# Two-layer perceiver on one core: where values, keys and rows of maxima stand in the steps of cross-attention

### What is the reference?

```python
# x: (4, 128, 128), ctx_1024: (4, 2048, 128), 16 heads of 8
qh, kh, vh = heads(norm(x) @ Wq + bq), heads(ctx @ Wk + bk), heads(ctx @ Wv + bv)
logits = einsum('bhsd,bhtd->bhst', qh, kh) / sqrt(8)       # layer 1: masked keys -> -inf
x = x + heads_back(softmax(logits) @ vh) @ Wo + bo
```

### What was edited?

Three things change. The tables of steps move: values from steps 6, 14, 22, 30 (those of the rows of maxima) to 4, 7, 8, 10, keys from 10, 17, 19, 26 to 12, 15, 16, 20, and in the first batch and beside the middle some pieces by a few steps. The parts of maxima are kept as float32 words whose upper halves are read as bf16, so each part is the truncation of what is left, and two instructions of five in `split_max` fall away. Rows of maxima of odd heads are copied by VectorE (`take_odd_rows`), those of even heads by ScalarE as before; PE waits for both.

```diff
--- before.py
+++ after.py
@@ -59,12 +59,12 @@
 MAXES_MORE = ((0, 2, 2, 2, 2), (2, 2))
 ROWS_AT = {6: 1, 14: 2, 22: 3, 30: 4}
 T_AT = (0, 2, 3, 4)
-V_AT = (6, 14, 22, 30)
-K_AT = (10, 17, 19, 26)
+V_AT = (4, 7, 8, 10)
+K_AT = (12, 15, 16, 20)
 ATTEND_AT = 5
 SUMS_AT = 2
 
-FIRST_AT = {("V", 0): (0, 3, 4, 5), ("M", 0): (7,), ("T", 2): (9, 10, 11, 12), ("K", 2): (13, 15, 16, 17), ("V", 1): (20, 22, 26, 30)}
+FIRST_AT = {("V", 0): (0, 3, 4, 5), ("M", 0): (7,), ("T", 2): (9, 10, 11, 12), ("K", 2): (13, 15, 16, 17), ("V", 1): (18, 20, 24, 26)}
 
 
 
@@ -170,14 +170,14 @@
 
 
 BESIDE = {
-    "PE": {(2, 9): "o_turn:00", (2, 11): "o_out:00", (3, 4): "a_turn:00", (3, 23): "a_qkv:00", (3, 27): "a_qkv:01",
-           (4, 5): "c_turn:01", (4, 8): "c_query:01", (4, 11): "c_stack:04", (4, 12): "c_stack:05", (4, 13): "c_stack:06",
-           (4, 15): "c_stack:07"},
-    "ACT": {(2, 9): "o_rows:00", (3, 4): "a_rows:00", (3, 24): "a_square:00", (3, 28): "a_square:01",
-            (4, 5): "c_rows:01", (4, 11): "c_take:04", (4, 12): "c_take:05", (4, 13): "c_take:06", (4, 15): "c_take:07"},
+    "PE": {(2, 9): "o_turn:00", (2, 11): "o_out:00", (3, 3): "a_turn:00", (3, 23): "a_qkv:00", (3, 27): "a_qkv:01",
+           (4, 5): "c_turn:01", (4, 9): "c_query:01", (4, 11): "c_stack:04", (4, 13): "c_stack:05", (4, 14): "c_stack:06",
+           (4, 17): "c_stack:07"},
+    "ACT": {(2, 9): "o_rows:00", (3, 3): "a_rows:00", (3, 24): "a_square:00", (3, 28): "a_square:01",
+            (4, 5): "c_rows:01", (4, 11): "c_take:04", (4, 13): "c_take:05", (4, 14): "c_take:06", (4, 17): "c_take:07"},
     "DVE": {(2, 11): "o_add:00", (2, 12): "a_stats:00", (3, 0): "a_apply:00", (3, 1): "a_once:00", (3, 23): "a_bias:00",
             (3, 27): "a_bias:01", (3, 28): "a_length:00", (3, 30): "a_length:01",
-            (4, 1): "c_stats:01", (4, 3): "c_apply:01", (4, 8): "c_split:01"},
+            (4, 1): "c_stats:01", (4, 3): "c_apply:01", (4, 9): "c_split:01"},
 }
 
 POOL_FIRST, POOL_NEXT, POOL_LAST, POOL_AFTER = "a_rstd:00", "a_res:00 a_values:00 a_values:01", "c_rstd:01", "c_qexp:02 c_qexp:03"
@@ -346,6 +346,10 @@
 
     ctx = ExitStack()
     with ctx:
+        def upper(parts):
+
+            return parts[:, :, :].bitcast(BF16).rearrange("p i (w half) -> p i w half", half=2)[:, :, :, 1]
+
         def sb(name, shape, dt=F32):
             return ctx.enter_context(nc.sbuf_tensor(name, shape, dt))
 
@@ -383,9 +387,7 @@
         sums = sb("sums", [P, QUADS, P])
         attn_tok = sb("attn_tok", [P, B, D])
         max_part = sb("max_part", [P, 2, CHUNKS, 2])
-        neg_max = sb("neg_max", [P, 4])
-        neg_rest = sb("neg_rest", [P, 4])
-        neg_split = sb("neg_split", [P, 4, 4], BF16)
+        neg_part = sb("neg_part", [P, 4, 4])
         rden = sb("rden", [P, H])
 
         wx = [{n: sb(f"wx{l}_{n}", [P, D]) for n in ("q", "k", "v", "o")} for l in range(2)]
@@ -841,6 +843,7 @@
                 pe.wait_ge(sem("v_ready"), 4 * (B + 1))
                 pe.wait_ge(sem("k_evacuated"), 4 * (B + 1))
                 pe.wait_ge(sem("max_rows_ready"), 4 * B)
+                pe.wait_ge(sem("max_rows_odd"), 4 * B)
                 pe.wait_ge(*done("a_bias", 0, 1))
                 pe.wait_ge(*done("a_rows", 0, 0))
                 keep_clock(0, KEEP["middle"])
@@ -848,6 +851,7 @@
                     work[kind](l, i)
                 for kind, l, i in MID_LAST:
                     pe.wait_ge(*done(RELEASED_BY[kind], l, i))
+                pe.wait_ge(sem("max_rows_odd"), 4 * B + 1)
 
             return work, between
 
@@ -1106,7 +1110,7 @@
 
             return spread(v.rearrange("p (a b) -> p a b", b=1), 2, n)
 
-        def dve_middle0(dve, link, attend, take_max):
+        def dve_middle0(dve, link, attend, take_max, take_odd_rows):
 
             def mean_and_var(src, g):
                 for b in pair(g):
@@ -1312,6 +1316,7 @@
                 dve.wait_ge(sem("rotl_ready"), 2)
                 for kind, l, i in MIDDLE["DVE"]:
                     work[kind](l, i)
+                take_odd_rows(B, 0)
 
             return work, between
 
@@ -1780,6 +1785,8 @@
 
                 for earlier in BEFORE[what]:
                     pe.wait_ge(*freed(earlier))
+                    if earlier[0] == "R":
+                        pe.wait_ge(sem("max_rows_odd"), 4 * earlier[1] + earlier[2] + 1)
 
             def turn_context(n, q):
 
@@ -1884,7 +1891,7 @@
                 pe.wait_ge(sem("neg_split_ready"), 4 * n + j + 1)
                 for i in range(4):
                     e, p = i % 2, i // 2
-                    last = pe.matmul(ps[head_rows(e, SPECIAL), bank_of(("R", n, j)), p * P:(p + 1) * P], neg_split[:, i, :],
+                    last = pe.matmul(ps[head_rows(e, SPECIAL), bank_of(("R", n, j)), p * P:(p + 1) * P], upper(neg_part)[:, i, :],
                                      ident_bf[:, :], start=True, stop=True)
                 last.then_inc(sem("r_psum"), 1)
 
@@ -1893,6 +1900,7 @@
                 s, j = STEPS * n + k, k // QSTEPS
                 if k % QSTEPS == 0 and e == 0:
                     pe.wait_ge(sem("max_rows_ready"), 4 * n + j + 1)
+                    pe.wait_ge(sem("max_rows_odd"), 4 * n + j + 1)
                 free_banks(("E", s, e))
                 for u in range(2):
                     t = 2 * (k % QSTEPS) + u
@@ -2090,10 +2098,9 @@
                     act.wait_ge(sem("q_exp_ready"), 2)
                 if n in (B, B + 2) and j < 2:
                     act.wait_ge(*done("c_qexp", 0, n - B + j))
-                for e in range(2):
-                    last = copy(q_exp[head_rows(e, SPECIAL), 2 * j:2 * j + 2, n % B, :],
-                                ps[head_rows(e, SPECIAL), bank_of(("R", n, j)), 0:2 * P].rearrange("r (p q) -> r p q", p=2))
-                last.then_inc(sem("max_rows_ready"), 1)
+                copy(q_exp[head_rows(0, SPECIAL), 2 * j:2 * j + 2, n % B, :],
+                     ps[head_rows(0, SPECIAL), bank_of(("R", n, j)), 0:2 * P].rearrange("r (p q) -> r p q", p=2))\
+                    .then_inc(sem("max_rows_ready"), 1)
 
             def exponentials(n, k, e, n0):
 
@@ -2216,6 +2223,17 @@
                                 ps[:, bank_of(("V", n, q)), :].rearrange("p (t h d) -> p t h d", t=4, h=H))\
                    .then_inc(sem("v_ready"), 1)
 
+            def take_odd_rows(n, j):
+
+                dve.wait_ge(sem("r_psum"), 4 * n + j + 1)
+                if n == 0 and j == 1:
+                    dve.wait_ge(sem("q_exp_ready"), 2)
+                if n in (B, B + 2) and j < 2:
+                    dve.wait_ge(*done("c_qexp", 0, n - B + j))
+                dve.tensor_copy(q_exp[head_rows(1, SPECIAL), 2 * j:2 * j + 2, n % B, :],
+                                ps[head_rows(1, SPECIAL), bank_of(("R", n, j)), 0:2 * P].rearrange("r (p q) -> r p q", p=2))\
+                    .then_inc(sem("max_rows_odd"), 1)
+
             def first_keys_rest(q):
 
                 cols = slice(q * BANK, (q + 1) * BANK)
@@ -2247,13 +2265,11 @@
 
                 dve.wait_ge(sem("max_taken"), STEPS * n + QSTEPS * (j + 1))
                 chunks = max_part[:, :, :, :].rearrange("p a c e -> p a e c")
-                dve.tensor_reduce(neg_max[:, :].rearrange("p (a e) -> p a e", a=2), chunks, AX.X, ALU.max, negate=True)
                 if n or j:
                     dve.wait_ge(sem("r_psum"), 4 * n + j)
-                link(dve.tensor_reduce(neg_split[:, :, 1].rearrange("p (a e) -> p a e", a=2), chunks, AX.X, ALU.max, negate=True))
-                dve.tensor_tensor(neg_rest[:, :], neg_max[:, :], neg_split[:, :, 1], ALU.subtract)
-                link(dve.tensor_tensor(neg_split[:, :, 2], neg_max[:, :], neg_split[:, :, 1], ALU.subtract))
-                dve.tensor_tensor(neg_split[:, :, 3], neg_rest[:, :], neg_split[:, :, 2], ALU.subtract)\
+                link(dve.tensor_reduce(neg_part[:, :, 1].rearrange("p (a e) -> p a e", a=2), chunks, AX.X, ALU.max, negate=True))
+                link(dve.tensor_tensor(neg_part[:, :, 2], neg_part[:, :, 1], upper(neg_part)[:, :, 1], ALU.subtract))
+                dve.tensor_tensor(neg_part[:, :, 3], neg_part[:, :, 2], upper(neg_part)[:, :, 2], ALU.subtract)\
                    .then_inc(sem("neg_split_ready"), 1)
 
             def attend(n):
@@ -2272,6 +2288,8 @@
                 for kind, b, i in aux_of(n, k):
                     if kind == "V":
                         take_values(b, i)
+                    elif kind == "R":
+                        take_odd_rows(b, i)
                     elif kind == "A":
                         attend(b)
                     elif kind == "M":
@@ -2304,6 +2322,8 @@
                     take_first_keys()
                     for m in range(MAXES_FIRST[0]):
                         take_max(0, m)
+                    dve.wait_ge(sem("q_exp_ready"), 1)
+                    take_odd_rows(0, 0)
                     dve.wait_ge(sem("mask_loaded"), loads["mask_loaded"])
```

(4 more changed lines are left out.)

### What did one profiled run look like?

One profiled execution on the slowest core, in us unless ns is written; L12 is line 12 of the kernel. 1 busy time (PEld: TensorE's weight loads), 2 busy tenths in 40 slices (PEclk: granted clock), 3 DMA queues, 4 the chain that ended last, 5 costly groups with the idle time before them and its releaser, 6 DMA issues.

```text
span 713.8 us, 20649 instructions
## 1 busy us (share of the span) xinstructions
PE 616.4 (86%) x8641; PEld 408.1 (57%) x8643; DVE 503.0 (70%) x787; ACT 468.8 (66%) x933; POOL 170.1 (24%) x210
## 2 busy tenths in 40 slices
PE   5988999978989998878688777998998999977997
PEld 3346566646666556555366545665666666644665
DVE  5748788868899824556875688888889999233432
ACT  3756778857788875765764646787887989812221
POOL 3262700510340541603500411132150000000000
PEclk9989999989999999899899998999999999978999
DMA  4646674427406516000000002405415324000000
GB/s 115 186 136 233 194 243 160 120 38 260 141 28 233 182 53 245 1 1 1 1 1 1 0 1 42 150 10 182 134 55 186 111 76 128 3 1 1 0 1 15
DMA packets 33240, 65.49 MB, mean 92 GB/s; under 512 B 11611, under 2 KB 19973, under 8 KB 31733
## 3 DMA queue, kind: packets, MB, share of 16 engines
q1 hardware_dynamic: 33148, 64.18, 28.7%
HBM read 42.18 MB, written 21.25 MB: 89 GB/s over the span
## 4 chain that ended last, share of the span: by engine, by line
PE 52%; DVE 24%; ACT 13%; issue 6%; DMA 1%; POOL 1%; SPq 1%; POOLq 0%; DVEq 0%; ACTq 0%
PE ps L1922 11%; DVE max_part L2241 10%; ACT probs L2104 7%; PE ps L1901 6%; PE ps L1843 4%; PE ps L1821 4%; PE ps L1809 4%; PE ps L905 2%; PE ps L906 2%; PE ps L912 2%; ACT kstack L1027 1%; DVE neg_rest L2254 1%; PE ps L805 1%; DMA k_once<-k_part 1%; PE ps L826 1%
## 5 line engine op out<-in xcount | busy, mean ns | idle before, releaser
L2241 DVE TENSOR_REDUCE max_part<-ps 128x2 f32<-128x1024 f32 x256 | 301.1, 1218 | 45.6 <-PE ps L1843 45.3
L2104 ACT ACTIVATE probs<-ps 128x512 f32<-128x512 f32 x512 | 276.8, 596 | 81.1 <-PE ps L1901 78.0
L1922 PE MATMUL ps<-probs,vones 128*9 128x128 f32 x4096 | 164.8, 278 | 9.3 <-issue 6.8
L1843 PE MATMUL ps<-kstack,q_both 52*128 52x512 bf16 x512 | 156.5, 393 | 10.7 <-DVE max_part L2241 5.6
L1901 PE MATMUL ps<-q_both,kstack 52*128 52x128 bf16 x2048 | 156.8, 221 | 2.1 <-DVE vones L2215 1.3
L1922 PEld LDWEIGHTS ps<-probs,vones 128*9 128x9 f32 x4096 | 88.4, 91 | 58.4 <-ACT probs L2104 27.4
L1901 PEld LDWEIGHTS ps<-q_both,kstack 52*128 52x128 bf16 x2048 | 109.4, 95 | 8.6 <-issue 5.0
L1843 PEld LDWEIGHTS ps<-kstack,q_both 52*128 52x128 bf16 x512 | 46.8, 95 | 69.1 <-issue 43.4
L2366 POOL CAST k_part<-k_rest 128x512 bf16<-128x512 f32 x28 | 17.1, 609 | 206.0 <-ACT k_rest L2083 205.3
L1821 PE MATMUL ps<-wx_v,ctxT 128*128 128x128 f32 x256 | 38.5, 295 | 5.0 <-DVE vones L2215 2.7
L1821 PEld LDWEIGHTS ps<-wx_v,ctxT 128*128 128x128 f32 x256 | 32.2, 197 | 10.2 <-ACT probs L2104 4.8
(11 more groups left out here) (266 smaller groups left out, 843.4 us busy)
## 6 DMA issues: line engine op xcount, KB each, us to landing
kstack<-k_twice SPq DMA_DIRECT2D x124, 128.0 KB, 2.7
k_twice<-k_part SPq DMA_DIRECT2D x16, 512.0 KB, 7.0
k_once<-k_part SPq DMA_DIRECT2D x16, 512.0 KB, 7.5
kstack<-k_once SPq DMA_DIRECT2D x124, 64.0 KB, 2.6
ctx_dram<-ctxT SPq DMA_DIRECT2D x4, 1024.0 KB, 5.3
ctxT<-ctx_dram SPq DMA_DIRECT2D x4, 1024.0 KB, 6.6
ctx_in<-in_ctx SPq DMA_DIRECT2D x3, 1024.0 KB, 5.2
ctx_in<-in_ctx SPq DMA_DIRECT2D x4, 256.0 KB, 3.7
```

Of the source, the lines that this page charges most:

```text
L1843: last = pe.matmul(ps[:, BANK_OF["X", n, m][e], :], q_max[head_rows(e, ROWS), p, n % B, :], kstack[head_rows(e, ROWS), n % 2, p, c * BANK: ...
L1922: last = pe.matmul(ps[32 * i:32 * i + VW, ACC, j * P:(j + 1) * P], vones[:, n % 2, t, 4 * j + i, :], probs[:, s % SLOTS, e, 2 * u + p, :], ...
L2104: act.activation(probs[:, s % SLOTS, e, :, :], ps[:, bank_of(("E", s, e)), :].rearrange("p (t q) -> p t q", t=4), ACT.Exp, scale=HD ** -0. ...
L2241: dve.tensor_reduce(max_part[:, m // CHUNKS % 2, m % CHUNKS, :], ps[:, lo:lo + 2, :], AX.X, ALU.max)\
```

### How fast was the old version?

| | us |
|---|---|
| median of 3 runs | 714.06 (711.51 to 715.01) |
| the profiled execution | 715.62 |
| its span | 713.8 |
| PE busy | 616.4 (86%) |
| VectorE (DVE) busy | 503.0 (70%) |
| ScalarE (ACT) busy | 468.8 (66%) |
| GpSimd (POOL) busy | 170.1 (24%) |

### What was predicted before the run?

The prediction took cross-attention's engines to run close to each other, with VectorE setting the pace in the last batches. It summed 3 us of added VectorE work - 5 - 3 = -5 us to 709 us, range 698 to 722.

### Did it help?

New time over old: 1.0077, so slower.

| | us |
|---|---|
| before, median of 20 runs | 712.44 (703.45 to 719.61) |
| changed kernel, median of 20 runs | 717.11 (709.97 to 722.53) |
| ratio, changed to before | 1.0077 (95% interval 1.0047 to 1.0107) |

The change makes the kernel slower by 0.8%, about 5.5 us. The two profiled executions say the opposite (715.62 us before, 711.3 us after), because single executions of either kernel lie up to 9 us from the median and these two fell on either side.

The account below looks back on a forecast made before the run.

Parts of the forecast that it names:

- 12 us for the 32 copies: Cross-attention, VectorE: 32 added copies of odd heads' rows, about 0.38 us each going by ScalarE's 370 ns, 12 us of work.
- 6 us of a shorter split: Split, per quarter: one 170 ns reduction and one subtraction removed, overlapping, about 0.2 us of the chain, 32 times, 6 us.
- the credit for moving values and keys: Cross-attention: 5 us back from PE's waits for parts of maxima and 3 us from PE and ScalarE resuming sooner.
- 5 us for splits that GpSimd no longer delays: Keys at steps 12 to 20: GpSimd's subtractions meet fewer maxima chains, 5 of PE's 8.2 us of waits come back.
- 3 us for values that no longer stand behind the rows: Values leave the rows' step: PE and ScalarE resume 0.1 us sooner in each of some 28 places, 3 us.
- let 3 of its 6 us through: Of about 6 us net work added to VectorE, 3 reach the end, where VectorE sets the pace (last batches).
- strongest opposite case: Bunching in steps 4 to 20 leaves VectorE no catching up; 32 copies in the open, 714 + 12 = 726 us; slower 0.30.

### Why was the prediction wrong?

The prediction was 709 us, faster by 5; the kernel became slower by 0.8%, 717.11 us against 712.44. That this still lies inside the stated 698 to 722 is owed to the width of the range. The main cause: the rows of odd heads were moved to VectorE, which paces much of cross-attention (busy for 42.22 of 43.6 us in one pass of the kernel before). With those rows given back to ScalarE and all else as changed, the kernel took 706.99 us, ratio to before 0.990 (0.985 to 0.994); with that move alone made in the kernel before, 723.13 us, ratio 1.013 (1.009 to 1.017). The other two parts together gain about 1.0%.

**VectorE's work was counted well.** The forecast took 12 us for the 32 copies, by ScalarE's time for the same copy, and let 6 us of a shorter split stand against them: 6 us more work. Measured: the copies are 13.5 us (422 ns each), and with the shorter split VectorE's busy time grew by 6.7 us at the old steps and by 8.5 at the new.

**The step that failed first is the credit for moving values and keys:** 5 us for splits that GpSimd no longer delays, and 3 us for values that no longer stand behind the rows, 8 us in all. By the new steps alone the kernel took 710.35 us, a ratio of 0.997 (0.993 to 1.001), some 2 us and not separable from nothing; made last, on top of the other two parts, they move the ratio from 1.005 to 1.008, which is no gain at all. For the 3 us no trace shows a gain: with the new steps alone PE's idle time before the value products went from 5.0 to 5.8 us (1.6 of these for another tile, q_parts), and ScalarE's before its exponentials from 81.1 to 80.7. The mechanism of the 5 us was right; what failed is taking PE's waits for time at the end. A subtraction of the split, 0.82 us long in one place before, ended with GpSimd's subtraction beside it, and the steps alone cut its mean from 411 to 175 ns and PE's wait for the parts from 8.2 to 0.6 us. The Trainium skill, "SBUF — State Buffer", section "SBUF: two separate sides", says that VectorE and GpSimd share one port pair, which whichever starts first holds for its whole instruction; on VectorE's side this concerns, among others, instructions with two SBUF inputs, against a GpSimd instruction that reads SBUF. The trace agrees: in the kernel before, each of the 21 subtractions of the split that took over 0.25 us, up to 1.13, ran beside a GpSimd instruction, while the single-input reductions before them never took more than 0.172 us, even beside GpSimd's subtraction.

**The second step that failed is how much of VectorE's work reaches the end:** the forecast let 3 of its 6 us through, "where VectorE sets the pace (the last batches)". At the old steps that size was right: copies and shorter split together cost 0.5% (ratio 1.0049), 3.5 us. At the new steps they move the ratio from 0.997 to 1.008, 7.8 us, nearly all of the added work. And the place was wrong: in the last pass VectorE is busy for 25.75 of 37.9 us, and the copies cost 0.2 us there, against 1.8 in the seventh pass.

**What took the gain back** stood in the forecast only as its strongest opposite case, which put 12 us on the copies and let the bunching keep VectorE from catching up. Both parts were real. The copies cost 9.3 us by themselves and, going by the ratios 0.990 and 1.008, some 13 us on top of the other two parts; the bunching was small. Compare two stretches of the second layer, from one copy of the sums to the next: the sixth pass, which projects keys for a later batch ("with keys"), and the seventh, which does not. In the batch without keys GpSimd is idle, so nothing was to be won there; the new steps alone lengthened it from 43.6 to 44.6 us with the same VectorE work, VectorE's waits for score blocks going from 0.6 to 1.5 us. The batch with keys gained 2.1. Lengths and VectorE's busy time, each from one trace, in these two; the last column adds up the third, sixth, seventh and eighth pass, all at full granted clock in all six kernels:

| kernel | ratio to before | VectorE busy, whole kernel, us | batch with keys: length, VectorE busy | without keys: length, VectorE busy, difference | four passes |
|---|---|---|---|---|---|
| before | 1 | 503.0 | 50.0, 44.65 | 43.6, 42.22, 1.4 | 181.7 |
| new steps alone | 0.997 | 498.4 | 47.9, 42.93 | 44.6, 42.26, 2.3 | 180.4 |
| new steps, upper halves | 0.990 | 492.6 | 47.6, 42.44 | 44.1, 41.76, 2.3 | 179.1 |
| odd rows alone | 1.013 | 517.3 | 51.2, 46.57 | 45.2, 44.01, 1.2 | 186.2 |
| upper halves, odd rows | 1.005 | 509.7 | 50.3, 45.80 | 44.5, 43.31, 1.2 | 183.0 |
| all three | 1.008 | 506.9 | 48.9, 44.30 | 45.9, 43.69, 2.2 | 184.8 |

The four passes, half of cross-attention, come in the order of the ratios, with a third to somewhat over half of each change in the whole time: 3.1 us longer with all three parts, 4.5 with the odd rows alone. The batch without keys is VectorE's busy time plus a constant: 1.2 to 1.4 us with the old steps, 2.2 to 2.3 with the new (2.1 and 2.5 in the two kernels told of next). So every copy on VectorE lands there nearly in full, and bunched values leave VectorE about 0.9 us more without work. PE's busy time grows with the length too (41.54 to 43.06 us for the same products), so this comparison alone does not single out VectorE; the fill below does. Over these kernels the time goes only roughly as VectorE's busy time: from the best to the worst, 24.7 us more of it cost 2.3%, 16.5 us, but all three parts have 2.8 us less of it than upper halves with odd rows and are not faster.

**Time or handover.** Two kernels took the copies apart, on the changed kernel without odd rows on VectorE. A fill of the same 422 ns on VectorE that nobody waits for brought the ratio to before from 0.990 to 0.998; VectorE's wait and signal with a fill of 60 ns in the copy's place brought it to 0.995. The first accounts for 1.1 of the 1.8 us that the batch without keys loses, the second for 0.2. The handover shows where values now come in the step after the rows and get the rows' bank: PE waits there for the odd rows, 0.48 us in one place and 2.9 us in the whole trace. It also shows before a quarter's first scores, where the copy stands behind maxima in VectorE's queue. That the two effects add up to all of the loss is not shown: 0.8% and 0.5% against 1.8%, with intervals of about 0.4% on each ratio. Neither kernel has what the change has, a long copy that PE waits for, and none copies the odd rows earlier in VectorE's queue.

### What carries over to other kernels?

Where three engines run within a few per cent of each other, compare each stage's length with each engine's busy time in it, over two or three variants: the engine whose busy time plus a constant gives the length is the first suspect for setting the pace. Give it work that nobody waits for: if the stage grows by nearly as much, as here by 1.1 us for 1.4, it should get no new work, even if another engine is relieved by as much. A wait that a move takes away is not yet time at the end (here 7.6 us of PE's waits went, and some 2 us of time), and it counts only in the stages that had it; look at the stages without it for what the move costs there. And take a change of several parts apart before it is kept or dropped: here two of three parts gained 1.0%, and the third turned that into a loss.

### What did the runs show of the hardware?

A copy of only four partitions by 256 from PSUM took VectorE 422 ns. ScalarE's copies from PSUM in the kernel before took 370 ns for 4x256 elements, 374 for 64x256 and 392 for 128x256: there, few partitions make a copy hardly cheaper. In the kernel before, VectorE's subtractions of 128x4 elements took a median of 160 to 170 ns and up to 1.13 us where GpSimd was at work beside them. The granted clock differed from one execution to the next in the part between the two cross-attentions, and the length of that part with it: 167.2 us at 0.93, 168.7 at 0.92 and 171.7 at 0.90 in three kernels with nearly the same instructions there. That alone spreads single traces by some microseconds.
